# Expert weights turned to bf16 in 224 pieces of 512 KB, without pacing, in place of 56 paced pieces of 2 MB

## What was changed

`convert` now runs through 224 pieces of 128 source rows (1 MB of f32 read, 512 KB of bf16 written) in place of 56 of 512 rows. The wait on `t_c` is gone; at most two pieces are in flight as before. The expert loads wait for four times the count on the same two semaphores.

```diff
-PACE = [10 * n for n in range(56)]
 RING = 7
...
                 for n in range(n0, n1):
                     if n >= 2:
                         g.wait_ge(d_cv[n % 2], 16 * (n // 2))
-                    if PACE[n] > 0:
-                        g.wait_ge(t_c, PACE[n])
-                    src = w1_h if n % 8 < 4 else w2_h
-                    r0 = (1 + n // 8) * 2048 + (n % 4) * 512
-                    g.dma_start(out=web_h[n * 256:(n + 1) * 256, :].rearrange("r (h x) -> (r h) x", x=2048),
-                                in_=src[r0:r0 + 512, :]).then_inc(d_cv[n % 2], 16)
-
-            convert(0, 56)
+                    src = w1_h if n % 32 < 16 else w2_h
+                    r0 = (1 + n // 32) * 2048 + (n % 16) * 128
+                    g.dma_start(out=web_h[n * 64:(n + 1) * 64, :].rearrange("r (h x) -> (r h) x", x=2048),
+                                in_=src[r0:r0 + 128, :]).then_inc(d_cv[n % 2], 16)
+
+            convert(0, 224)
...
                     for k in range(2):
-                        g.wait_ge(d_cv[k], 16 * 4 * v)
+                        g.wait_ge(d_cv[k], 16 * 16 * v)
```

## The computation

```python
x = x + _layernorm(attn0(_layernorm(x)))          # x: (8, 2048, 1024) f32, causal softmax attention
h = _layernorm(x)
u = h + attn1(_layernorm(h, ln1_g, ln1_b))        # second causal attention
z = _layernorm(u, ln2_g, ln2_b)
top_v, top_i = top_k(z @ gate_W + gate_b, 2)
w = softmax(top_v)
for e in range(8):                                # exp_W1[e]: 1024 x 4096 f32, exp_W2[e]: 4096 x 1024 f32
    u = u + w_full[:, e:e+1] * (gelu(z @ exp_W1[e] + exp_b1[e]) @ exp_W2[e] + exp_b2[e])
out = x + _layernorm(u)
```

## Where the time went without the edit

| what | us |
|---|---|
| median of 3 runs | 3210.58 |
| lowest and highest | 3155.88, 3213.56 |
| the profiled execution's own time | 3158.15 |
| its span, slowest core (core 7) | 3156.6 |
| spans of cores 0 to 7 | 3085.6 to 3156.6 |
| median landing time of a conversion `web<-cc_W` | 37.9 |
| PE busy in all | 2440.0 |

### Its profile

How to read it: one execution, slowest core, us unless ns; L and a number is a source line. 1 busy time by engine, 2 the same in 40 slices (tenths; PEclk the granted TensorE clock), 3 DMA queues, 4 the chain that set the end, 5 groups by cost and what they waited for, 6 DMA issues and landing times.

```text
span 3156.6 us, 44647 instructions; the slowest of 8 cores (3085.6 to 3156.6 us)
## 1 busy us (share of the span) xinstructions
PE 2440.0 (77%) x16176; PEld 1293.8 (41%) x16176; DVE 694.4 (22%) x1261; ACT 1003.7 (32%) x1670; POOL 577.1 (18%) x600
## 2 busy tenths in 40 slices
PE   5999951355579999078719999999999999999930
PEld 2333310111234332022307666656666656656710
DVE  5422120222353212022420111101101101111025
ACT  0355541344214665056403212212212212212300
POOL 0000000000000000000153333433343333333200
PEclk9999985677889999588959999999999999999975
DMA  9899999989926999994547612659812117153136
GB/s 190 144 119 113 147 132 120 126 138 126 120 89 92 109 130 116 123 135 123 107 108 134 233 21 48 234 171 294 271 27 35 27 21 253 28 172 89 28 100 226
DMA packets 107488, 396.02 MB, mean 125 GB/s; under 512 B 47232, under 2 KB 47488, under 8 KB 88720
## 3 DMA queue, kind: packets, MB, share of 16 engines
q0 software_dynamic: 83776, 309.02, 56.6%
q1 hardware_dynamic: 23504, 84.14, 8.4%
HBM read 749.22 MB, written 182.27 MB: 295 GB/s over the span
## 4 chain that ended last, share of the span: by engine, by line
PE 65%; DMA 13%; another core or an unknown queue 10%; issue 5%; DVE 4%; ACT 3%; SPq 0%; ACTq 0%; DVEq 0%; POOLq 0%
PE sc L753 21%; PE fb L769 10%; PE cV L769 5%; PE cS L769 5%; DMA X<-xcore 4%; DMA x1s<-X 4%; PE sc L655 4%; PE cV L677 4%; PE fb L582 3%; PE fb L579 3%; PE fb L576 3%; PE cS L677 3%; PE fb L586 2%; PE sc L661 1%
## 5 line engine op out<-in xcount | busy, mean ns | idle before, releaser
L753 PE MATMUL sc<-XT,W1C 128*128 128x256 bf16 x5888 | 666.1, 276 | 56.8 <-ACT MID L1290 48.9
L1266 ACT ACTIVATE PR<-sc 128x1024 bf16<-128x1024 f32 (+3 forms) x640 | 561.1, 894 | 381.5 <-PE sc L661 227.8
L1290 ACT ACTIVATE MID<-sc,B1V 128x256 bf16<-128x256 f32 x736 | 336.8, 474 | 1003.5 <-PE sc L753 967.3
L753 PEld LDWEIGHTS sc<-XT,W1C 128*128 128x128 bf16 x5888 | 580.1, 99 | 144.0 <-issue 66.1
L655 PE MATMUL sc<-SL,KT 64*128 64x512 bf16 (+3 forms) x1280 | 235.7, 364 | 346.5 <-ACT PR L1266 343.5
L769 PE MATMUL fb<-W2C,MID 128*128 128x512 bf16 x1472 | 437.8, 379 | 0.7 <-issue 0.7
L655 PEld LDWEIGHTS sc<-SL,KT 64*128 64x128 bf16 x1280 | 63.9, 93 | 574.5 <-issue 570.9
L769 PE MATMUL cV<-W2C,MID 128*128 128x512 bf16 x736 | 279.0, 379 | 0.3 <-issue 0.3
L769 PE MATMUL cS<-W2C,MID 128*128 128x512 bf16 x736 | 278.9, 379 | 0.2 <-issue 0.2
L473 POOL DMA_INDIRECT W2C<-web,WIX x176 | 174.0, 988 | 430.2 <-PE fb L769 409.5
L441 POOL DMA_DIRECT2D web<-cc_W x56 | 28.1, 503 | 1221.0 <-PE cS L677 739.7
(11 more groups left out here) (132 smaller groups left out, 1641.7 us busy)
## 6 DMA issues: line engine op xcount, KB each, us to landing
web<-cc_W POOLq DMA_DIRECT2D x56, 2048.0 KB, 37.9
X<-xcore SPq DMA_DIRECT2D x24, 512.0 KB, 7.1
WS<-wb SPq DMA_DIRECT2D x5, 2048.0 KB, 46.9
x1s<-X SPq DMA_DIRECT2D x16, 512.0 KB, 28.5
W1C<-cc_W POOLq DMA_DIRECT2D x16, 512.0 KB
FX<-x1s SPq DMA_DIRECT2D x16, 512.0 KB, 3.7
W2C<-cc_W POOLq DMA_DIRECT2D x16, 512.0 KB
FU<-u_rows SPq DMA_DIRECT2D x16, 512.0 KB, 4.8
```

Of the source, the lines that this page charges most:

```text
L753: i = t.matmul(out=banks[hc % 4][:, 0:256], lhsT=W1C[c][:, kc * 512 + (hc % 4) * 128:kc * 512 + (hc % 4) * 128 + 128], rhs=XT[v % 2][:, kc ...
L1266: s.activation(out=PR[u % RING][:].rearrange("p (h c) -> p h c", h=2)[:, :, j * 128:512], in_=sc[u % 2][:].rearrange("p (h c) -> p h c", h ...
L1290: s.activation(out=MID[:, hc * 256:(hc + 1) * 256], in_=banks[hc % 4][:, 0:256], func=AF.Gelu, bias=B1V[n % 2][:, hc:hc + 1]).then_inc(s_g ...
```

## Measured

The edit saved 6.2% of the run time.

The changed kernel takes 2966.69 us (median of 4 runs, 2951.64 to 3194.12) against 3186.05 us before (4 runs, 3155.88 to 3213.56). The ratio is 0.938, with a 95% interval of 0.933 to 0.943. A run in which the cores of one die get a lower clock takes up to 230 us longer (the 3194.12 us), and all ratios in this document leave such runs out, so that each rests on three or four runs of the kernel named. The profiled execution took 2962.89 us, its slowest core (core 3) spans 2961.3 us; the other cores span 2897.3 to 2937.0 us.

The account below looks back on a forecast made before the run. It took the attentions to be bound by transfers, not TensorE, and then the experts by the conversions' end. The first expert's load 170 to 220 us earlier turned 3,158 us into about 2,965 us; predicted 2,970 us, range 2,890 to 3,110 us.

Parts of the forecast that it names:

- The shrinking wait: In the attentions, VectorE's 379 us waiting for X shrinks to a quarter to a third, returning 250 to 285 us.
- The end of the attentions: The two attentions end near 1,270 us where they ended at about 1,545 us.
- The second bound: First expert's load waits for conversions ending at 1,325 to 1,375 us and goes out 170 to 220 us earlier.
- The way to the other side: Conversions: small pieces cost 7 us each, not 4.8, ending past 1,720 us; kernel about 3,300 us; slower by over 2%: 0.08.

## Afterwards

### Why the prediction was right

The forecast was 2,970 us in a range of 2,890 to 3,110 us, 0.85 for faster by over 2%; measured were 2966.69 us and a ratio of 0.938 (0.933 to 0.943).

**The main cause is the size of the pieces: with two of 512 KB in flight the conversions' queue on a DMA engine keeps running empty, and a tile of `X` gets through.** A tile's store lands in a median of 19.4 us where it took 28.5 and, with no pause of the conversions, up to 80, and the last scores of the attentions start 248 us earlier. With the pieces cut to 512 KB but still tied to the attentions, the kernel took 0.934 (0.930 to 0.938) of the time before, with the whole change on the same chip 0.939 (0.932 to 0.945). With the untying alone it took 1.100 (1.085 to 1.115). The whole gain is the size; the untying is worth nothing that can be measured once the pieces are small, and by itself costs 10%.

**The shrinking wait: right in direction and near in size, wrong in how it works.** The forecast read the 36 and 26 us of a store and a load as the backlog of two 2 MB conversions ahead of them, and let the waits shrink to between a quarter and a third with it. VectorE's waits for `X` went from 378.8 to 130.6 us, 0.34, so 248 us came back where 250 to 285 were forecast. That the number of bytes in flight matters was shown by putting eight small pieces in flight: the stores of `X` took 53.3 us in place of 19.4 and the kernel 1.051 of the time before. But a tile does not stand behind a backlog. It is cut into packets of 4 KB that alternate with the conversions' packets of 32 KB: 256 tile packets for a load and a store beside 261 conversion packets with two large pieces untied, and 260 in the kernel before (475.06 to 555.50 us). On 16 engines that is 16 conversion packets of 4.8 us each, an estimate of 78 us from the counts, where the store took 80.0. Beside eight small pieces it is 169 packets, about 50 us, measured 53.3; beside two small pieces 54 packets, about 16 us, measured 19.4. So the quarter to a third did not follow from a quarter of the bytes: that it came out near 0.34 was in part luck.

One part was not seen ahead: SyncE puts a load and a store out 0.4 us apart on one queue, and the store lands nearly as long again behind the load (41.6 and 80.0 us beside two large pieces untied; 11.4 and 19.4 us in the changed kernel).

The Trainium skill, "DMA: Bandwidth & Descriptors", section "Queues, rings and completion order", says that each DMA engine takes turns between the queues that it has work for and drains a whole packet from one before it switches. The packet counts agree with it: one for one where the conversions' queue always holds work, and 4.7 tile packets for one of the conversions where two small pieces leave it empty at times. (The page counts several descriptors to a packet; whether the profile's packets are the same unit no run here shows.)

**The end of the attentions: right in kind, 25 us too early.** Forecast near 1,270 us from 1,545; the last scores start at 1294 us (1286 to 1313 us over the eight cores).

**The second bound, right and needed.** The forecast had GpSimd reach the end of the conversions at 1,325 to 1,375 us and the experts wait for it. The last piece went out at 1386.5 us on the slowest core and the first expert's load 0.7 us later, 157 us earlier than before; forecast were 170 to 220. From 160.6 to 1386.5 us there are 223 steps of 5.5 us, 1226 us in all. The forecast's sum was 1,075 us plus 100 to 150 us for the attentions' own transfers, so the duration came out at its upper end; it was counted from 150 us, 11 us too early. That bound costs 62 us: the first expert matmul comes 176 us behind the last scores' start and came 114 us behind it before (158 to 192 us and 111 to 114 us over the eight cores). Leaving out one seventh of the conversions took the bound away: GpSimd waited for the attentions again, the experts began at 1399 us, and the kernel took 2915 us.

**What made up for it.** The load went out 157 us earlier, but the first expert matmul came 186.5 us earlier. Before, the experts also had to wait for the routing, which starts only when the attentions end (112 us from the load's issue to the first matmul, 48 of them GpSimd's wait for the routing's result); now the routing is done while GpSimd still converts, and 83 us are left, although GpSimd now stands 25 us before the gather of the tokens where it stood 4. From the first expert matmul to the end another 9 us were gained (1500.0 and 1491.2 us). The forecast carried a gain of the load of 170 to 220 us through to the end unchanged; that it landed within 4 us of the median was luck, since the load came 157 us earlier and these two gains, which it did not name, made up the rest.

**The way to the other side did not come.** It priced small pieces as less efficient, at 7 us each (by its own figures that makes some 3,330 us for the kernel, not 3,300). They took 5.5 us over the whole stretch with the tiles' traffic among them, and 4.7 us over the last nine steps (1344.2 to 1386.5 us) with hardly any, no more than a quarter of the 18.9 to 19.9 us of a large piece. With eight in flight they took 5.2 us over the whole stretch, 20.7 us for 2 MB, where the large pieces untied took 20.4.

The same busy time of TensorE (2440 us) shows that the clock added nothing of its own: the mean granted in the stage from 400 us is 0.85, where it was 0.73 before, but 1457 matmuls take 256 us there and 1416 took 244 us before. The lower mean went with the idling.

### What to carry to other kernels

Where a bulk transfer runs beside small ones that somebody waits for, look at how the two queues share the engines: the size of a packet on each, and whether the bulk's queue ever runs empty. Two pieces of 512 KB in flight kept the DMA engines as busy as two of 2 MB and let a 512 KB tile land in 11 to 19 us, where beside two of 2 MB that never paused it took 42 to 80, and beside eight of 512 KB 33 to 53. Smaller packets of the bulk, larger ones of the tiles, or one large piece in flight might do the same; no run here tried them.

Pacing the bulk by the progress of the work it disturbs is a remedy for a bulk that never lets the others pass (without it the large pieces cost 10%), and is worth nothing measurable once it does. When a stall goes, ask what was hidden behind it: here the bulk itself became the last to finish, and took 62 us back.

### What the runs showed of the hardware

- Two queues with work for the same DMA engines got packet for packet: while a load and a store of a 512 KB tile were under way (256 packets of 4 KB), 261 packets of 32 KB of the other queue started, at 4.8 us each. The pair took 82.1 us, and its queue used 4.6% of the engines' time.
- The landing times of two 512 KB tiles issued 0.4 us apart on one queue, beside the other queue's bulk: 41.6 and 80.0 us beside two 2 MB conversions (39.8 us each to land), 32.7 and 53.3 us beside eight of 512 KB (40.8 us), 11.4 and 19.4 us beside two of 512 KB (9.9 us).
- A small tile's wait depends on how deep the other queue is filled, not only on how large each of its transfers is: 19.4 against 53.3 us for a store at the same piece size.
- Converting DMAs from HBM to HBM with two in flight lose nothing by going from 2 MB to 512 KB: 4.7 us a piece over the last nine steps against 18.9 to 19.9 us for four times the bytes.
